# Second mixture-of-experts layer of a two-layer MetaFormer kernel: normalisation, routing and scatter spread over the first expert tiles

## The chip, the cores and the metric

One core of one Trainium2 chip. The metric is the device time of one execution in microseconds (us). All arithmetic is float32, with a few bf16 and float32r operands on TensorE.

## The reference, cut to what matters

The input is 4 x 32 x 32 tokens of 128 channels, 4096 tokens. Layer 0 is windowed attention and a mixture of experts; layer 1 is a whitening of the channels and a second mixture of experts. The change touches layer 1 alone:

```python
x = x + _L1_conv_ref(_ln_c(x), gamma, beta)     # whitening: one 128x128 matrix for all tokens
t = _to_tokens(x)
t = t + _L1_ffn_ref(_ln_t(t), router_w, router_b, w1, b1, wg, bg, wv, bv, w2, b2)

# _L1_ffn_ref
probs = jax.nn.softmax(xf @ router_w + router_b, axis=-1)
topk_p, topk_i = jax.lax.top_k(probs, 2)        # 2 of 8 experts for each token
h = einsum('td,edh->teh', xf, w1) + b1[None]
gated = silu(einsum('teh,ehf->tef', h, wg) + bg) * (einsum('teh,ehf->tef', h, wv) + bv)
y = einsum('tef,efd->ted', gated, w2) + b2
out = einsum('ted,te->td', y, gates)           # gates: topk_p at topk_i, 0 elsewhere
```

## The kernel before, in words

**Blocks.** The tokens are 8 blocks of 512 (four tiles of 128). In layer 1 each block goes through `white` (TensorE multiplies by the whitening matrix, L1225 to L1232; GpSimd adds a bias row to X, L595; VectorE adds the product, L891), `stats1` (VectorE's mean and variance, L811 to L817; GpSimd's power, L558), `rows` (VectorE L823; ScalarE writes the normalised rows twice into a row buffer, L723 and L726) and `turn` (TensorE transposes, L1240; ScalarE copies, L729). After each odd block `logits` (TensorE, L1247).

**Groups.** Two blocks make a unit of 1024 tokens. `route` (VectorE, L983 to L1003) takes the two best experts of each token, `gates` is ScalarE's exponential (L732), `place` (TensorE L1254 and L1256, VectorE L1005 to L1034) works out where each token goes, and `list` (VectorE, L1036 to L1068) makes the list of expert tiles that can start. `put` is an indirect DMA issued by GpSimd (L627): 128 rows go to their place in a table sorted by expert, the DRAM tensor `region`. A unit has 16 puts. The 71 expert tiles of the layer are cut in four groups of 8, 16, 16 and 31 (`MOE_GROUPS`); a group may be read when all puts of its unit have landed.

**Tiles.** SyncE waits at the head of each group for `sorted_in` (L489) and the list (L490), then fetches for each tile 128 rows (L506) and the row of the expert's bias (L509) into a ring of 16. Tile t then takes, at its own positions of the order: `xt`, transposes for two tiles together (TensorE L1264, ScalarE L738, VectorE L911); `up`, three 512-wide matmuls (L1282 to L1284), ScalarE's SiLU (L745), VectorE's product with the gate (L920); `ht`, transposes (L1289), ScalarE's copy (L750); `dn`, four matmuls (L1297) and VectorE's eviction (L927), which waits until the result of tile t - 4 has been written (L926); `out`, an indirect DMA issued by GpSimd (L613).

**The order.** No engine chooses: `second_layer` gives every step a position, `in_order` sorts by position and within one by the tuple `ORDER`, and every engine runs its part of the one sorted list `LAYER1`, each in order. Tile t has `up` at position TILE1 + t, `ht` one later, `dn` and `out` two later. `xt` of a pair stands one position ahead of its first `up`. Within one position `up`, `dn`, `out`, `xt`, `ht` come ahead of `rows`, `route`, `white`, `stats1`, `turn`, `logits`, `gates`, `place`, `list`, `put`. GpSimd's queue holds the puts, the outs, the bias adds of `white` and the powers of `stats1`. The bank of PSUM of a step comes from `bank_fills`; `white` takes banks 6 and 4 in turn, `dn` bank 4.

**Positions before.** All whitening (blocks 0 to 7) stands at 0 to 6.4, ahead of tile 0 at 8.5. So do the puts of units 0 and 1 and `route`, `place` and `list` of unit 2. `rows`, `turn` of blocks 6 and 7 stand at 12 to 15, unit 3's route at 17, its `place` and `list` at 18. The puts of units 2 and 3 go one to a tile, save four at position 8.

Of the kernel before, what the change touches and what calls it, by code (L numbers as in the profile page):

```python
# [18 lines left out]
BLOCKS = TOKENS // BLOCK  # L19
# [56 lines left out]
MOE_GROUPS = (8, 16, 16, 31)  # L76
# [16 lines left out]
for _name, _width in (("qk_bias", 4), ("v_bias", P), ("proj_bias", P), ("router0", E), ("router1", E),  # L93
# [24 lines left out]
COV_STEP = {"sum0": 0, "c_stats": 0, "yc": 1, "yturn": 2, "mean": 2, "cov": 3}  # L118


WHITE1 = (0, 1, 2, 3, 5, 5.4, 6, 6.4)
ROWS1 = (0.2, 1.2, 2.2, 3.2, 5.6, 5.7, 12, 13)
TURN1 = (1, 2, 3, 4, 6.6, 6.7, 14, 15)
ROUTE1 = (3, 4.3, 7, 17)
PLACE1 = (3, 4.3, 7, 18)
TILE1 = 8.5
PUT1 = {0: (3.5,) * 12 + (5.05,) * 2 + (5.2,) * 2,
        1: (5.8,) * 4 + (6.05,) * 4 + (6.45,) * 4 + (6.55,) * 4,
        2: (8,) * 4 + tuple(11 + n for n in range(12)),
        3: tuple(24 + n for n in range(16))}  # L130

ORDER = ("up", "Vm0", "Vm1", "O", "S", "J", "V0", "V1", "dn", "out", "xt", "ht",
         "a_y", "Kb0", "Kb1", "rows", "route", "white", "max", "sub", "J_add", "stats1", "a_stats", "Q_turn", "K_turn", "sum", "exp",
# [4 lines left out]
def tile_steps(layer, at):  # L138

    for t in range(TILES_MOE):  # L140
        T = layer * TILES_MOE + t
        if t % 2 == 0:
            yield at[t] - 1, "xt", layer * PAIRS_MOE + t // 2
        yield at[t], "up", T
        yield at[t] + 1, "ht", T
        yield at[t] + 2, "dn", T
        yield at[t] + 2, "out", T
# [31 lines left out]
def second_layer():  # L179

    for i in range(BLOCKS):
        b = BLOCKS + i
        yield WHITE1[i], "white", i
        yield WHITE1[i] + 0.1, "stats1", b
        yield ROWS1[i], "rows", b
        yield TURN1[i], "turn", b
        if b % 2:
            yield TURN1[i], "logits", b
    for u in range(len(MOE_GROUPS)):
        U = len(MOE_GROUPS) + u  # L190
        yield ROUTE1[u], "route", U
        yield ROUTE1[u], "gates", U
        yield PLACE1[u], "place", U
        yield PLACE1[u], "list", U
        for n in range(2 * UNIT):
            yield PUT1[u][n], "put", U * 2 * UNIT + n
    yield from tile_steps(1, [TILE1 + t for t in range(TILES_MOE)])

# [4 lines left out]

PAIRS_MOE = (TILES_MOE + 1) // 2
LAYER0, MIDDLE, LAYER1 = in_order(first_layer()), in_order(between()), in_order(second_layer())


# [38 lines left out]
def build(nc, x, const, halves, small, att_w, proj_w, w13, w2_0, w1gv, w2_1, gv_bias, b2, place, out):  # L246
    ctx = ExitStack()
    with ctx:
# [169 lines left out]

        def unit_rows(U):

            if U < len(MOE_GROUPS):
                return (rows_a, rowbuf[:, :, :].rearrange("p (j k) n -> p j k n", k=2), rows_a, rows_c)[U]
            return rows_b if U % 2 else rows_a
# [1014 lines left out]
```

## Time and profile before

| | us |
|---|---|
| three runs of the kernel: median | 927.54 |
| lowest, highest | 925.02, 934.43 |
| the profiled execution: its time | 927.54 |
| its span, first to last instruction | 925.7 |
| time around the span | 1.8 |
| layer 1 from its first `white` to its first `up` | 622.2 to 706.4 |
| its 71 tiles, first to last `up` | 706.4 to 897.0 |
| collecting the results and storing | 903 to 925.7 |

Times in the rows are microseconds from the start of the span. The engines are PE (TensorE matmuls), PEld (its weight loads), DVE (VectorE), ACT (ScalarE), POOL (GpSimd) and SPq (SyncE's queue). L613 is line 613 of the kernel. PEclk is the granted TensorE clock: 1.00 is 2.4 GHz, 0.50 is 1.2 GHz, and a mean over a stretch lies between.

### The profile page before, as it was taken

The page shows a single profiled execution, that of the slowest core. Times are in us where ns is not written, and L with a number is a line of the kernel's source. Part 1 is how long each engine was busy: PE and PEld are TensorE (multiplying, and loading weights), DVE is VectorE, ACT ScalarE, POOL GpSimd, SP SyncE. Part 2 cuts the span into 40 slices and gives each one's busy share as a digit, 9 for nine tenths or more (in the row PEclk, how much of TensorE's full clock was granted, in tenths as well). Part 3 has the DMA queues.
Part 4 walks back from the last instruction along what each step waited for, and adds up shares of the span by engine and source line. Part 5 has one row for each costly group of instructions (what it writes and reads, how often), then busy time and mean ns, then how long its engine had stood idle before and what let it go on. Part 6 is the DMA issues. An engine that isn't in the chain of part 4 may idle for free.

```text
span 925.7 us, 17267 instructions
## 1 busy us (share of the span) xinstructions
PE 641.8 (69%) x5696; PEld 448.8 (48%) x5696; DVE 450.1 (49%) x1258; ACT 349.4 (38%) x859; POOL 422.2 (46%) x417
## 2 busy tenths in 40 slices
PE   2778888888878575664988884885444667678770
PEld 1245555545445454553556553664333545556550
DVE  1576776955775343312334335647525352344434
ACT  1455655435343342332445442314123422234430
POOL 3354553554545255566233342102776445644440
PEclk9889999989888796777899997999676876899995
DMA  7000299996000111222323205000153413235307
GB/s 268 29 13 13 50 174 162 172 164 107 13 14 24 45 42 52 55 64 82 103 78 104 95 26 178 5 1 1 40 76 70 86 44 99 81 82 97 79 29 272
DMA packets 81206, 73.76 MB, mean 80 GB/s; under 512 B 9263, under 2 KB 70840, under 8 KB 80736
## 3 DMA queue, kind: packets, MB, share of 16 engines
q1 hardware_dynamic: 71792, 54.51, 28.1%
q0 software_dynamic: 8896, 17.47, 5.8%
q8 instruction: 49, 0.80, 0.4%
q10 hardware_dynamic: 432, 0.68, 0.2%
q14 instruction: 37, 0.30, 0.1%
HBM read 35.37 MB, written 38.16 MB: 79 GB/s over the span
## 4 chain that ended last, share of the span: by engine, by line
PE 27%; issue 15%; DVE 6%; POOL 4%; another core or an unknown queue 3%; ACT 3%; DMA 2%; POOLq 0%; DVEq 0%; ACTq 0%; SPq 0%
PE bank L1297 7%; PE bank L1282 5%; PE bank L1284 3%; PE bank L1283 3%; PE bank L1289 2%; POOL region L627 2%; PE bank L1330 2%; DMA fetched<-results 1%; POOL X L595 1%; DVE xl L914 1%; DVE X L961 1%; PE bank L1150 1%; PE bank L1264 1%; PE bank L1332 1%
## 5 line engine op out<-in xcount | busy, mean ns | idle before, releaser
L613 POOL DMA_INDIRECT results<-work,rowbuf x142 | 138.0, 972 | 198.5 <-ACT work L755 85.0
L920 DVE SCALAR_TENSOR_TENSOR work<-work,rowbuf,bank 128x256 f32<-128x256 f32 x142 | 68.2, 480 | 190.9 <-ACT work L745 147.4
L1282 PE MATMUL bank<-Wh,xl 128*128 x142 | 76.6, 539 | 87.2 <-DVE xl L914 36.2
L1297 PE MATMUL bank<-W,work 128*128 x568 | 103.2, 309 | 25.7 <-ACT work L750 11.4
L1297 PEld LDWEIGHTS bank<-W,work 128*128 128x128 f32 x568 | 90.9, 213 | 61.0 <-issue 52.4
L1150 PE MATMUL bank<-half 128*128 128x384 bf16 x484 | 106.0, 366 | 13.2 <-DVE X L891 8.5
L745 ACT ACTIVATE work<-bank 128x256 f32<-128x256 f32 x142 | 54.6, 384 | 147.7 <-PE bank L1284 79.3
L1282 PEld LDWEIGHTS bank<-Wh,xl 128*128 128x128 f32 x142 | 29.9, 211 | 109.9 <-issue 109.8
L627 POOL DMA_INDIRECT region<-rows_a,where x64 | 63.3, 989 | 22.3 <-issue 19.5
L1150 PEld LDWEIGHTS bank<-half 128*128 128x128 bf16 x484 | 50.5, 108 | 46.6 <-issue 15.9
L750 ACT ACTIVATE work<-bank 128x256 f32<-128x256 f32 x142 | 54.3, 382 | 25.1 <-PE bank L1289 10.3
L1215 PE MATMUL bank<-PT,Vm 64*32 64x64 f32 x2048 | 42.2, 223 | 30.0 <-issue 19.0
L1284 PE MATMUL bank<-Wl,xh 128*128 x142 | 61.8, 435 | 0.0
L1283 PE MATMUL bank<-Wh,xh 128*128 x142 | 61.5, 433 | 0.0
L1289 PE MATMUL bank<-C,work 128*128 128x128 f32 x284 | 59.9, 296 | 0.0
L710 ACT ACTIVATE PT<-bank 128x1024 f32<-128x1024 f32 x32 | 32.8, 1024 | 67.3 <-PE bank L1201 62.6
L1215 PEld LDWEIGHTS bank<-PT,Vm 64*32 64x32 f32 x2048 | 34.2, 110 | 47.0 <-issue 45.5
L558 POOL TENSOR_TENSOR rstd_m<-var_m,C 128x4 f32<-128x4 f32 x16 | 16.6, 1036 | 83.4 <-DVE var_m L817 83.4
L587 POOL TENSOR_TENSOR Sx<-Sx,srec 128x1024 f32<-128x1024 f32 x24 | 45.6, 1902 | 16.8 <-DVE srec L882 16.7
L1192 PE MATMUL bank<-Kbd,Q 32*64 32x256 f32 x512 | 46.5, 427 | 9.1 <-ACT Kbd L703 4.2
L865 DVE TENSOR_REDUCE smax<-bank 128x16 f32<-128x1024 f32 x32 | 38.4, 1201 | 14.9 <-PE bank L1192 14.8
L1289 PEld LDWEIGHTS bank<-C,work 128*128 128x128 f32 x284 | 39.9, 155 | 0.0
(230 smaller groups left out, 1231.0 us busy)
## 6 DMA issues: line engine op xcount, KB each, us to landing
region<-pad SPq DMA_DIRECT2D x16, 1040.0 KB
rowbuf<-region SPq DMA_DIRECT2D x142, 65.0 KB
fetched<-results SPq DMA_DIRECT2D x16, 512.0 KB, 4.5
spare<-w1gv_dram SPq DMA_DIRECT2D x8, 640.0 KB
spare<-b_dram SPq DMA_DIRECT2D x71, 64.0 KB
results<-work,rowbuf POOLq DMA_INDIRECT x142
work<-w_dram SPq DMA_DIRECT2D x8, 256.0 KB, 2.8
W<-w_dram SPq DMA_DIRECT2D x2, 1024.0 KB, 12.1
```

Of the source, the lines that this page charges most:

```text
L613: pool.indirect_dma_start(results[layer], bass.IndirectOffsetOnAxis(ap=at, axis=0), ysb[:, T % YRING, :], None, bounds_check=PAIRS - 1, oo ...
L627: pool.indirect_dma_start(region[layer], bass.IndirectOffsetOnAxis(ap=at, axis=0), unit_rows(U)[:, n // 2, n % 2, :], None, bounds_check=R ...
L745: act.activation(sg[:, i % 2, :], bank[:, b, 0:FF], ACT.Silu).then_inc(sg_sb, 1)
L750: act.activation(hT[:, i % 2, :], bank[:, b, 0:FF], ACT.Copy).then_inc(free("ht", i), 1)
L920: v.scalar_tensor_tensor(out=hh[:, i % 2, :], in0=sg[:, i % 2, :], scalar=rowbuf[:, i % RING, GATE_AT:GATE_AT + 1], in1=bank[:, b, FF:2 * FF],
L1150: nc.tensor.matmul(bank[:, b, 0:3 * P], before_b, half[:, :].bitcast(BF16), start=True, stop=True)
L1215: last = mm(bank[o:o + 32, b, w * WIN:(w + 1) * WIN], Vm[r, 2 * k + w, j, q * 32:(q + 1) * 32], PT[r, 4 * q + j, w * WIN:(w + 1) * WIN], s ...
L1282: mm(bank[:, b, :], low, wh, start=True, stop=False)
L1283: mm(bank[:, b, :], high, wh, start=False, stop=False)
L1284: mm(bank[:, b, :], high, wl, start=False, stop=True).then_inc(fill_done("up", i), 1)
L1289: last = nc.tensor.transpose(bank[:, b, ft * P:(ft + 1) * P], hh[:, i % 2, ft * P:(ft + 1) * P], ident)
L1297: last = mm(bank[:, b, 0:P], hT[:, i % 2, ft * P:(ft + 1) * P], W2[layer][:, bass.ds(experts[i] * FT + ft, 1), :].rearrange("p a n -> p (a ...
```

## The change

The eight tables of positions of layer 1 are replaced. Blocks 0 to 3 keep their positions. Blocks 4 to 7 move from ahead of the tiles into them: their `white` goes to 8, 10, 16 and 18, with one position between each of their own steps (`stats1`, `rows`, `turn`, `logits`). Unit 0's puts all stand at 4. Unit 1 is routed at 5, placed at 6, and its puts go two to a tile at 8 to 15. Unit 2 is routed at 16, placed at 17; its puts go two to a tile at 19 to 26. Unit 3 is routed at 24, placed at 25; its puts go one to a tile at 27 to 42. Tile 0 stands at 8 instead of 8.5. No instruction is added or taken away, no buffer or wait is changed in the code.

```diff
-WHITE1 = (0, 1, 2, 3, 5, 5.4, 6, 6.4)
-ROWS1 = (0.2, 1.2, 2.2, 3.2, 5.6, 5.7, 12, 13)
-TURN1 = (1, 2, 3, 4, 6.6, 6.7, 14, 15)
-ROUTE1 = (3, 4.3, 7, 17)
-PLACE1 = (3, 4.3, 7, 18)
-TILE1 = 8.5
-PUT1 = {0: (3.5,) * 12 + (5.05,) * 2 + (5.2,) * 2,
-        1: (5.8,) * 4 + (6.05,) * 4 + (6.45,) * 4 + (6.55,) * 4,
-        2: (8,) * 4 + tuple(11 + n for n in range(12)),
-        3: tuple(24 + n for n in range(16))}
+HEAD1 = {0: 0, 1: 1, 2: 2, 3: 3, 4: 8, 5: 10, 6: 16, 7: 18}
+ROUTE1 = (3, 5, 16, 24)
+TILE1 = 8
+PUT1 = {0: (4,) * 16, 1: tuple(8 + n // 2 for n in range(16)), 2: tuple(19 + n // 2 for n in range(16)),
+        3: tuple(27 + n for n in range(16))}
...
     for i in range(BLOCKS):
-        b = BLOCKS + i
-        yield WHITE1[i], "white", i
-        yield WHITE1[i] + 0.1, "stats1", b
-        yield ROWS1[i], "rows", b
-        yield TURN1[i], "turn", b
+        b, s, gap = BLOCKS + i, HEAD1[i], 1 if i >= 4 else 0
+        yield s, "white", i
+        yield s + gap + 0.1, "stats1", b
+        yield s + 2 * gap + 0.2, "rows", b
+        yield s + 1 + 3 * gap, "turn", b
         if b % 2:
-            yield TURN1[i], "logits", b
+            yield s + 1 + 4 * gap, "logits", b
     for u in range(len(MOE_GROUPS)):
-        U = len(MOE_GROUPS) + u
-        yield ROUTE1[u], "route", U
-        yield ROUTE1[u], "gates", U
-        yield PLACE1[u], "place", U
-        yield PLACE1[u], "list", U
+        U, s = len(MOE_GROUPS) + u, ROUTE1[u]
+        yield s, "route", U
+        yield s, "gates", U
+        yield s + (u > 0), "place", U
+        yield s + (u > 0), "list", U
```

## Rows read from the trace of the kernel before

**Rows 1.** Busy time of each engine by stretch: start:end, length, then engines with instructions
```profile
core 0: us, PE busy (x) PEld busy (x) DVE busy (x) ACT busy (x) POOL busy (x), PEclk, DMA share, GB/s
650.00:706.00 56.00, 22.53 (x132) 17.72 (x132) 27.50 (x132) 10.60 (x22) 41.66 (x43) 0.68 0.29 58
706.00:814.00 108.00, 75.05 (x355) 57.96 (x355) 40.14 (x125) 37.29 (x94) 58.59 (x62) 0.79 0.34 77
```

**Rows 2.** The same of L1282 alone, one for each tile: its count is tiles
```profile
706.30:732.50 26.20, 4.33 (x8) 1.75 (x8) 0.85 0.58 99
732.50:751.80 19.30, 2.53 (x4) 1.00 (x4) 0.73 0.20 49
751.80:814.30 62.50, 12.04 (x20) 4.75 (x20) 0.78 0.28 76
814.30:897.50 83.20, 18.96 (x39) 7.33 (x39) 1.00 0.35 77
```

**Rows 3.** Timeline, POOL's puts (L627) and SyncE's fetches (L506): start, length
```profile
650.16 1.06 POOL L627 DMA_INDIRECT region<-rows_a,where  x1 [0.18 <-issue]
...
674.16 0.98 POOL L627 DMA_INDIRECT region<-rows_a,where  x1 [0.30 <-issue]
...
678.02 0.34 SPq L506 DMA_DIRECT2D rowbuf<-region  x1
...
703.54 0.97 POOL L627 DMA_INDIRECT region<-rows_b,where  x1 [0.30 <-issue]
...
707.27 0.33 SPq L506 DMA_DIRECT2D rowbuf<-region  x1
```

**Rows 4.** Timeline of layer 0's first fetches and the transposes that wait for them
```profile
315.12 5.13 SPq L506 DMA_DIRECT2D rowbuf<-region  x9
...
317.68 0.48 PE L1264 MATMUL bank<-C,rowbuf 128*128 128x128 f32 x1 [0.21 <-DMA rowbuf<-region]
```

**Rows 5.** Timeline of VectorE: end of unit 1's list, unit 3's route and list
```profile
668.29 0.16 DVE L1068 CAST todo<-exp_f 1x16 int32<-1x16 f32 x1
...
734.62 0.22 DVE L990 TENSOR_TENSOR lg<-bank,S 128x64 f32<-128x64 f32 x1
...
748.12 0.17 DVE L1068 CAST todo<-exp_f 1x31 int32<-1x31 f32 x1
```

**Rows 6.** Timeline of one whitening block at the low clock
```profile
669.41 0.69 DVE L891 TENSOR_TENSOR X<-X,bank 128x512 f32<-128x512 f32 x1 [0.96 <-remote]
...
670.16 2.10 PE L1150 MATMUL bank<-half 128*128 128x384 bf16 x6 [4.85 <-DVE X L891]
...
672.05 1.55 PE L1231 MATMUL bank<-matrices,Wh 128*128 128x128 f32 x8
```

**Rows 7.** Layer 0: one stretch of outs (8), of puts (13), and two outs
```profile
340.00:378.20 38.20, 7.77 (x8) 0.70 0.19 51
...
340.00:378.20 38.20, 12.84 (x13) 0.70 0.19 51
...
345.05 0.98 POOL L613 DMA_INDIRECT results<-work,rowbuf  x1 [0.31 <-issue]
...
348.89 0.97 POOL L613 DMA_INDIRECT results<-work,rowbuf  x1 [0.30 <-issue]
```

**Rows 8.** Timeline of VectorE's L823, beside a bias add of GpSimd and alone
```profile
632.02 1.22 DVE L823 SCALAR_TENSOR_TENSOR nmr_m<-mv_m,rstd_m 128x4 f32<-128x4 f32 x1 [1.13 <-POOL rstd_m L558]
...
636.46 0.16 DVE L823 SCALAR_TENSOR_TENSOR nmr_m<-mv_m,rstd_m 128x4 f32<-128x4 f32 x1 [1.12 <-POOL rstd_m L558]
```

**Rows 9.** Timeline: `up` of tiles 0, 19, 35 and 70 of layer 1
```profile
706.37 0.79 PE L1282 MATMUL bank<-Wh,xl 128*128 x1 [6.52 <-DVE xl L911]
...
770.63 0.48 PE L1282 MATMUL bank<-Wh,xl 128*128 x1
...
820.15 0.48 PE L1282 MATMUL bank<-Wh,xl 128*128 x1
...
896.97 0.49 PE L1282 MATMUL bank<-Wh,xl 128*128 x1 [0.67 <-DVE xl L911]
```

## The prediction

> **What bounds the kernel now.** I read first the busy time by stretch, then the count of `up` by stretch, then the timelines of GpSimd and SyncE. Layer 1 has three regimes. From 650 to 706 us GpSimd is busy 41.7 of 56 us and TensorE 22.5 [rows 1]; GpSimd's puts and outs follow each other every 1.28 us (three take 3.84 [rows 7]), so with the gap of about 0.3 us behind each it is in truth hardly ever free. There it issues the 32 puts of units 0 and 1, from 650.16 to 703.54, with the bias adds and powers of blocks 4 to 7 among them [rows 3], and the first tile waits behind all that, at 706.37 [rows 9]. From 706 to 814 the tiles run beside 32 puts and the rest of the routing: the 32 tiles take 26.2, 19.3 and 62.5 us, that is 3.28, 4.83 and 3.13 us each, at a granted clock of 0.85 to 0.73 [rows 2]. From 814 on nothing but tiles is left: 39 in 83.2 us, 2.13 us each at the full clock of 2.4 GHz [rows 2]. So each put, whitening block or route that sits between tiles costs something, and the end is set by the time at which the last of them is over and by how many tiles are then left.
>
> **What is moved.** The work is the same; only the order of every queue changes. I follow one marker, the start of `up`, through five stretches.
>
> 1. *First tile.* The head of the layer is as before up to unit 0's first put at 650.16. Now all 16 follow each other: the last starts at 650.16 + 15 x 1.28 = 669.4, not at 674.16. From the last put of a unit to the first fetch passed 3.86 us (674.16 to 678.02) and 3.73 us (703.54 to 707.27) [rows 3]; from the first fetch to the transposes of the second tile, which `xt` needs too, 2.56 us (315.12 to 317.68) [rows 4]. Unit 1's list, ahead of the first tile on VectorE, ends at 668.45 [rows 5] and isn't in the way. 669.4 + 3.9 + 2.6 = 675.8; for the transposes, two copies and their hand-overs I add 2.7 by estimate (between 1.5 and 4). First `up` at 678.5, 27.9 us ahead of 706.37. That is the whole gain.
>
> 2. *Tiles 0 to 7.* The nearest row is the same eight tiles, with two blocks' `rows` and `turn`, one `logits` and puts beside them: 26.2 us [rows 2]. To this comes, first, `white` and `stats1` of blocks 4 and 5. One block holds TensorE for 3.4 us at the low clock (670.16 to 673.60) and VectorE for 0.7 us [rows 6], and then VectorE's statistics. Behind them wait, on TensorE, the next tile's `up` and `dn` (for block 5 `dn` wants the same bank 4, which is free only after GpSimd's bias add and VectorE's add), on VectorE the next L920. Ends: nothing, if all of it lies in time that TensorE waits for GpSimd anyway, and 5.5 us a block, if none does. I take 4.5, as the queues are in order and no second tile is ready to fill in: 9 us. Second, a new gate. Unit 1's puts are now between the tiles, two behind each out, the last at position 15; `xt` of tiles 8 and 9 stands at the same position and reads what they wrote. TensorE stands from `dn` of tile 5 until: its end and eviction (1 us), out, put 30 (2 x 1.28), then from the start of put 31 3.8 + 2.6 = 6.4 us. Sum 10 us. Behind `xt` wait `ht` of tile 6, `logits` of block 5 and every later tile. The floor of this wait is 6.4 us, should GpSimd be ahead, which it can't be, as out 5 needs `dn` 5. 26.2 + 9 + 10 = 45.2; tile 8 at 723.7. Before it was at 732.5: of the 27.9 us, 8.8 are left. The 12 puts here cost GpSimd 15 us, which the 45 cover.
>
> 3. *Tiles 8 to 10.* Here stand `white` of blocks 6 and 7 and unit 2's route, place and list. Unit 3's took VectorE from 734.62 to 748.3 in among tiles [rows 5], and the four tiles around it took 19.3 us against 4 x 3.13 = 12.5 [rows 2]: 6.8 us for a route between tiles. It was free of this before, since unit 2 was routed while nothing but GpSimd mattered. 3 x 3.13 + 6.8 + 2 x 4.5 = 25.2; tile 11 at 748.9. Bounds: 16 (both blocks hidden) to 31.
>
> 4. *Tiles 11 to 18.* Unit 2's 16 puts, two to a tile, and unit 3's route. GpSimd alone needs 3 x 1.28 = 3.84 us a tile, 30.7 for eight. The route adds up to 6.8: 37.5. The nearest stretch with this mixture is in layer 0: 8 outs and 13 puts around a route took 38.2 us [rows 7], with three puts more 42. I take 40; tile 19 at 788.9. Before, tile 19 started at 770.6 [rows 9].
>
> 5. *Tiles 19 to 34*, one put each, as from 751.8 to 814.3 before: 16 x 3.13 = 50.0, tile 35 at 838.9. *Tiles 35 to 70* without puts: 35 steps of 2.13, 74.7. Last `up` at 913.6.
>
> Before, the last `up` is at 896.97 [rows 9], and what follows (last outs, sums, stores) is untouched. The change costs 16.6 us. On the profiled execution's 927.54 us (span 925.7 and 1.8 around it), which is also the median of the three runs, that is 944.1: slower by 1.8%. In sum: 28 us earlier to start, then 9 + 10 + 9 + 7 us more for blocks, gate and route inside the tiles, and the rest from 16 puts moved between tiles, which also put off the point at which only tiles are left from tile 32 to tile 35.
>
> What I cost at nothing: SyncE's queue (it waits for the puts and waits again for nothing else), the two ScalarE table loads of a route (in the 6.8), the whitening's first four blocks, and the second and third gate. Unit 2's last put is at position 26 and `xt` of tile 24 at 31, five tiles of 3.13 us for 6.4 us. Unit 3's is at 42 and `xt` of tile 40 at 47: five tiles of 2.13 = 10.6 us for out-to-transposes of some 10. That cover is thin; without it the loss is up to 5 us.
>
> **A rule against the trace.** Beside a bias add of GpSimd one L823 took 1.22 us, alone 0.16 [rows 8]. The Trainium skill (SBUF — State Buffer, "Who interferes with whom") says that a VectorE instruction with two inputs in SBUF is blocked by a GpSimd instruction reading SBUF, for its whole length. By that rule the three bias adds now amid tiles could each hold VectorE for their 1.27 us, 3.8 us together, and the sum would be 948; L920, L911 and L927 read PSUM for one input and would not be held, so by the rows I leave the sum at 944.
>
> **The rivals.**
> - *Hidden in GpSimd's cadence, not slower but faster.* With two puts a tile GpSimd needs 3.84 us while a tile alone needs TensorE only 2.13; blocks and routes could lie in that difference. Place: stretches 2 to 4. GpSimd after put 15: a bias add, 16 puts, six outs, two powers, a second bias add, 33 us from 670.6, and 6.4 + 2.7 behind: tile 8 at 713. Then 3 x 3.13 + 6.8 = 16.2, 8 x 3.84 = 30.7, 50.0, 74.7: last `up` at 884.6, 12.4 us early, 915 us. It decides if outs never wait for `dn`. For it: 1.28 us steadily from 650 on. Against it: with one put a tile, GpSimd's 2.56 us, a tile took 3.13 already [rows 2], so it does wait.
> - *No change.* Blocks are hidden (18 us less), but the gate makes TensorE lose the clock and something is not made up: up to 927. For it: a clock of 0.68 from 650 to 706 shows room on TensorE [rows 1]. Against: TensorE's order is fixed, it can't use that room for other tiles.
> - *Worse, gates of units 2 and 3 bite as well.* If GpSimd is two tiles late (results may be up to four tiles late, L926), each costs 3 to 7 us, and a block 5.5: 960.
>
> **How the numbers follow.** A measurement of this kernel tells about 1% (9 us) from no change. Forecast, 935 to 957 us: 0.57. Worse, above: 0.18. No change: 0.14. Faster: 0.11. The range leaves out most of the faster case and the tail of the worse one: 926 to 964; the forecast's own is 935 to 957. Faster by over 1% (under 918.3): 0.11; within 1%: 0.14; slower: 0.75.
>
> **What would show it.** First `up` of layer 1 near 678; tile 8 at 715 to 732 with TensorE idle for about 10 us before its L1264, released by the fetch; VectorE's unit 2 route amid tiles 8 to 10; tile 19 later than 771 and tile 35 later than its 820.15 before [rows 9]; the last puts beside tiles 33 and 34; 2.13 us a tile behind. The forecast is wrong if tile 19 starts before 771, or if GpSimd's idle time between put 15 and put 63 is below 25 us (at 944 it is some 50).

## The result, and the profile after

The changed kernel takes 967.14 us (median of four runs, 962.99 to 967.79) against 930.98 (four runs, 925.02 to 934.52): a ratio of 1.0385, 95% interval 1.0314 to 1.0458. The forecast was 944.1 in a range of 926 to 964. Slower was forecast at 0.75 and came; the size, 36.2 us, is 2.2 times the 16.6 of the forecast. Executions fall into a fast and a slow state: ratios compare fast ones alone, and the profiled execution of the changed kernel (976.7 us) was a slow one and isn't among its four.

The profiled execution of the changed kernel has a span of 974.9 us, and its layer 1 begins 15.0 us later than before's though nothing ahead of it was changed. So I compare marks counted from the first bias add of layer 1's `white` on GpSimd: 622.2 before, 637.2 after. The same kernel profiled once more (run e12_changed_again) has the same marks within 1.6 us; the kernel before, profiled again (e14_before_again), agrees within 1.2 us up to tile 19 and ends 5.7 us later. Differences of less than some 6 us at the last mark therefore mean little.

| `up` of tile, us from the first bias add | 0 | 8 | 11 | 19 | 35 | 70 |
|---|---|---|---|---|---|---|
| before | 84.2 | 110.4 | 122.0 | 148.5 | 198.0 | 274.8 |
| forecast | 56.3 | 101.5 | 126.7 | 166.7 | 216.7 | 291.4 |
| after | 61.4 | 113.1 | 135.6 | 172.0 | 229.8 | 309.0 |

At tile 8 the change is 2.7 us behind, at tile 70 34.2. Its head start of 22.8 us is gone by tile 8, and another 31.5 us are lost behind that.

Busy time by stretch of the kernel after (start:end, length, engines with instructions, granted clock, DMA share, GB/s). The stretches answer to [rows 1]:
```profile
666.00:698.00 32.00, 5.72 (x31) 5.02 (x31) 9.61 (x46) 3.60 (x9) 21.14 (x22) 0.50 0.22 55
698.00:750.00 52.00, 27.42 (x133) 21.35 (x133) 11.39 (x41) 13.38 (x32) 21.03 (x21) 0.73 0.17 50
750.00:858.00 108.00, 66.06 (x325) 52.66 (x324) 46.57 (x170) 32.43 (x77) 54.95 (x57) 0.78 0.32 64
858.00:946.00 88.00, 69.53 (x379) 53.38 (x379) 36.63 (x96) 34.88 (x96) 40.71 (x43) 0.94 0.34 76
```
The same of `up` alone (L1277, before's L1282; all lines below the tables stand five lower); it answers to [rows 2]:
```profile
698.50:750.20 51.70, 4.77 (x8) 1.85 (x8) 0.73 0.17 49
750.20:777.80 27.60, 2.23 (x4) 0.90 (x4) 0.71 0.45 58
777.80:858.40 80.60, 12.74 (x20) 4.99 (x20) 0.81 0.28 66
858.40:946.70 88.30, 19.81 (x39) 7.73 (x39) 0.94 0.34 76
```
The first eight tiles take 51.7 us, not 26.2, the next four 27.6, not 19.3, and the twenty after them 80.6, not 62.5. In the first of these stretches TensorE is busy 27.4 of 52 us and GpSimd 21.0: both wait for each other. Timeline around tile 8 (start, length, and in brackets the idle time before and what ended it):
```profile
734.47 0.35 DVE L922 SCALAR_TENSOR_TENSOR work<-spare,rowbuf,bank 128x128 f32<-128x128 f32 x1 [0.57 <-remote]
735.60 0.97 POOL L608 DMA_INDIRECT results<-work,rowbuf  x1 [1.20 <-DVE work L922]
736.88 0.97 POOL L622 DMA_INDIRECT region<-rows_b,where  x1 [0.30 <-issue]
738.16 0.97 POOL L622 DMA_INDIRECT region<-rows_b,where  x1 [0.30 <-issue]
741.80 0.33 SPq L501 DMA_DIRECT2D rowbuf<-region  x1
745.31 0.45 PE L1259 MATMUL bank<-C,rowbuf 128*128 128x128 f32 x1 [14.31 <-DMA spare<-b_dram]
747.04 3.42 PE L1242 MATMUL bank<-S,work 128*128 128x8 f32 x16
750.32 0.77 PE L1277 MATMUL bank<-Wh,xl 128*128 x1
753.97 0.97 POOL L608 DMA_INDIRECT results<-work,rowbuf  x1 [14.84 <-DVE work L922]
```
This is the forecast gate, read downwards: tile 5's eviction, its `out`, the last two puts of unit 1, 3.6 us to the fetch, 3.5 us to the transposes. TensorE has then stood 14.31 us, and GpSimd in turn stands 14.84 us until the next `out`. It is the only such gate: in the waits of TensorE (us in all, times, longest) from 686 to 760 the first row stands, from 752 to 947 the second.
```profile
PE bank L1259 <- DMA spare<-b_dram: 35.4, 4, 18.0
```
```profile
PE bank L1259 <- DMA spare<-b_dram: 0.6, 1, 0.6
```
What follows shows on GpSimd. From put 15 to put 63 it was busy 82.56 of 139.5 us before and 89.10 of 184.5 after. Its waits in those stretches, first before:
```profile
POOL results L613 <- DVE work L927: 29.9, 10, 5.7
POOL rstd_m L558 <- DVE var_m L817: 2.2, 1, 2.2
```
then after:
```profile
POOL results L608 <- DVE work L922: 45.3, 11, 14.8
POOL rstd_m L553 <- DVE var_m L812: 20.8, 2, 14.8
```
So GpSimd is idle 95 us in place of 57: 15 more behind `dn`'s evictions and 19 more behind the statistics of blocks that are now amid tiles. Its last put goes out at 813.65 before and 869.83 after, 191.5 and 232.6 from the first bias add:
```profile
813.65 0.97 POOL L627 DMA_INDIRECT region<-rows_b,where  x1 [0.30 <-DVE work L927]
```
```profile
869.83 0.97 POOL L622 DMA_INDIRECT region<-rows_b,where  x1 [0.30 <-DVE work L922]
...
946.25 0.49 PE L1277 MATMUL bank<-Wh,xl 128*128 x1 [0.67 <-DVE xl L906]
```
From there to the last `up` it is 76.4 us; before, 83.3 to 896.97 [rows 9]. So the last put is 41.1 us later, of which 6.9 come back behind it, since three tiles fewer are then left.

### The profile page after: what moved, and what is told of

Read it like the earlier page. It is cut to its first block, busy times and chain, and to the rows that moved or that the text cites. A ratio compares the mean times of both kernels' runs of the same rounds, so it can differ in the third digit from the quotient of the medians.

```text
span 974.9 us, 17268 instructions
## 1 busy us (share of the span) xinstructions
PE 661.1 (68%) x5696; PEld 465.0 (48%) x5696; DVE 450.5 (46%) x1258; ACT 351.3 (36%) x861; POOL 422.3 (43%) x417
## 3 DMA queue, kind: packets, MB, share of 16 engines
q1 hardware_dynamic: 71792, 54.51, 27.4%
## 4 chain that ended last, share of the span: by engine, by line
PE 24%; issue 19%; DVE 5%; DMA 4%; ACT 3%; another core or an unknown queue 3%; POOL 3%; SPq 1%; POOLq 0%; ACTq 0%; DVEq 0%
PE bank L1292 6%; PE bank L1277 4%; PE bank L1279 3%; PE bank L1278 3%; PE bank L1284 2%; PE bank L1325 1%; DMA fetched<-results 1%; PE bank L1259 1%; DVE xl L909 1%; DVE X L956 1%; DMA results<-work,rowbuf 1%; PE bank L1327 1%; DMA spare<-b_dram 1%; PE bank L1145 1%
## 5 line engine op out<-in xcount | busy, mean ns | idle before, releaser
L915 DVE SCALAR_TENSOR_TENSOR work<-work,rowbuf,bank 128x256 f32<-128x256 f32 x142 | 68.1, 480 | 203.0 <-ACT work L740 145.8
L1277 PE MATMUL bank<-Wh,xl 128*128 x142 | 78.1, 550 | 100.0 <-DVE xl L909 37.1
L1292 PEld LDWEIGHTS bank<-W,work 128*128 128x128 f32 x568 | 94.3, 218 | 55.0 <-issue 45.1
L1292 PE MATMUL bank<-W,work 128*128 x568 | 104.8, 314 | 21.8 <-ACT work L745 13.6
L1145 PE MATMUL bank<-half 128*128 128x384 bf16 x484 | 109.9, 376 | 9.2 <-DVE work L922 6.3
L1277 PEld LDWEIGHTS bank<-Wh,xl 128*128 128x128 f32 x142 | 30.4, 214 | 121.9 <-issue 121.9
L1145 PEld LDWEIGHTS bank<-half 128*128 128x128 bf16 x484 | 52.1, 112 | 44.7 <-issue 16.6
L1259 PE MATMUL bank<-C,rowbuf 128*128 128x128 f32 x142 | 31.0, 296 | 43.9 <-DMA spare<-b_dram 36.0
L1187 PE MATMUL bank<-Kbd,Q 32*64 32x256 f32 x512 | 48.5, 432 | 10.7 <-ACT Kbd L698 4.1
```

Source lines behind the costliest of these rows:

```text
L915: v.scalar_tensor_tensor(out=hh[:, i % 2, :], in0=sg[:, i % 2, :], scalar=rowbuf[:, i % RING, GATE_AT:GATE_AT + 1], in1=bank[:, b, FF:2 * FF],
L1145: nc.tensor.matmul(bank[:, b, 0:3 * P], before_b, half[:, :].bitcast(BF16), start=True, stop=True)
L1277: mm(bank[:, b, :], low, wh, start=True, stop=False)
L1292: last = mm(bank[:, b, 0:P], hT[:, i % 2, ft * P:(ft + 1) * P], W2[layer][:, bass.ds(experts[i] * FT + ft, 1), :].rearrange("p a n -> p (a ...
```

## The experiments

None leaves out or changes a part of the computation; all move steps. "After with" starts from the changed kernel, "before with" from the kernel before. Unless a sentence says otherwise, marks are those of the table, each from one profile.

**The gate: unit 1's puts.** Run e1_puts_ahead, after with all of unit 1's puts ahead of the tiles; e2_one_tile_ahead, with each one position earlier:
```diff
-1: tuple(8 + n // 2 for n in range(16))
+1: (7,) * 16                              # e1_puts_ahead
+1: tuple(7 + n // 2 for n in range(16))   # e2_one_tile_ahead
```


> The changed kernel with unit 1's 16 puts all at position 7, ahead of the tiles, and nothing else moved. Theory (the gate: TensorE waits at the transposes of tile 8 for puts that stand between the tiles): the idle time of some 14 us before L1259 of tile 8 goes, but out 0 now waits behind 16 puts (to about 21 us after put 15), so 9 us come back at tiles 1 and 2; net 10 to 14 us less than the changed kernel's 967, so about 955. Rival (GpSimd's total work sets the time, and 80 puts and outs cost the same wherever they stand): within 3 us of 967. Second rival (the held-back outs cost more than the gate): over 970.

> The changed kernel with unit 1's puts one position earlier each (7 to 14 instead of 8 to 15), so that the last put stands one tile ahead of the transposes that read it. Gate theory: one tile's work of TensorE (3 to 5 us) moves into the wait, so 962 to 964. Rival (GpSimd's total): 967. Rival (the wait is the fetch's latency and doesn't depend on where put 31 stands): 967, and the same idle time before L1259.

e1: 962.53 against 939.81, ratio 1.0262 (1.0175 to 1.0349). First `up` comes 4.4 us later than after (65.8), as the second fetch is held up more than there (see *First tile* below), tiles 0 to 7 take 39.3 in place of 51.7, and the last `up` is at 300.7, 8.3 us earlier. Tile 8's transposes have no wait ahead of them:
```profile
728.51 0.38 PE L1259 MATMUL bank<-C,rowbuf 128*128 128x128 f32 x2
730.65 0.48 PE L1277 MATMUL bank<-Wh,xl 128*128 x1
```
e2: 965.23, ratio 1.0263 (1.0193 to 1.0333), last `up` at 305.7, and TensorE waits 10.10 us ahead of tile 8's transposes in place of 14.31, as one tile's work has moved into the wait. By the times e1 and e2 are level, the marks differ by 5.0. The gate is real, but taking it away gives back a quarter of the loss by the marks, a third by the ratios.

**Blocks 4 and 5.** Run e3_blocks45_ahead, after with both ahead of tile 0; e4_both, that with e1's puts:
```diff
-HEAD1 = {0: 0, 1: 1, 2: 2, 3: 3, 4: 8, 5: 10, 6: 16, 7: 18}
+HEAD1 = {0: 0, 1: 1, 2: 2, 3: 3, 4: 5, 5: 6, 6: 16, 7: 18}
-gap = 1 if i >= 4 else 0
+gap = 1 if i >= 6 else 0
```


> The changed kernel with blocks 4 and 5 whitened, normalised and turned at 5 to 7, ahead of tile 0, all else as changed (the gate too). Theory (a block between tiles costs about 4.5 us and hides before tile 0, as TensorE waits there for the fetch anyway): first up later by 0 to 2 us, tile 8 about 9 us earlier, so 956 to 959. Rival (blocks lie in time in which TensorE waits for GpSimd, so they are free where they are): 967 or up to 5 us more, as the first tile is late.

> e1 and e3 together: unit 1's puts at 7 and blocks 4 and 5 ahead of the tiles. If gate and blocks are separate prices that add up: 967 - 12 - 10 = about 945. If they hide each other (either one fills the same wait): 953 to 956, no better than the better of e1 and e3.

e3: 978.71, ratio 1.0425 (1.0369 to 1.0481); last `up` at 313.2. e4: 963.27, ratio 1.0254 (1.0174 to 1.0334); 298.1. e3, for which 956 to 959 was expected, is no faster than the changed kernel: its first `up` is 11.2 us later, tiles 0 to 7 take 43.0, and the gate again holds TensorE:
```profile
743.80 0.45 PE L1259 MATMUL bank<-C,rowbuf 128*128 128x128 f32 x1 [13.37 <-DMA spare<-b_dram]
```
From e1 to e4 tiles 0 to 7 fall from 39.3 to 29.4 us, 9.9 less (9 had been taken for the two blocks), but the first `up` comes 6.8 later and the times of the two are level. The blocks' price amid tiles is real and so is their price ahead of them; net they cost nothing that was measured.

**Unit 2's route.** Run e5_route2_ahead, e4 with unit 2 routed, placed and listed ahead of tile 0 again:
```diff
-ROUTE1 = (3, 5, 16, 24)
+ROUTE1 = (3, 5, 7.2, 24)
+PLACE1 = (3, 6, 7.4, 25)
-yield s + (u > 0), "place", U
+yield PLACE1[u], "place", U
...
```


> e4 with unit 2's route, place and list also ahead of tile 0 (7.2 and 7.4 instead of 16 and 17). I measure from layer 1's first bias add on GpSimd to the last up: 274.8 us before, 309.0 changed, 298.1 in e4; and tile 8 to 11, 11.6 before, 22.5 changed, 21.8 in e4. Theory A (the route chunk amid tiles costs 7 us and more, since VectorE's 10 us can't be shared): tile 8 to 11 falls to 13 to 15, tile 0 is 5 to 10 us later but hidden behind unit 1's puts, last up at 291. Rival (what leaves the tiles comes back ahead of tile 0): 296 to 300.

954.69 against 938.79, ratio 1.0155 (1.0085 to 1.0224); last `up` at 290.8, 7.3 earlier than e4. `up` by stretch in e4, then in e5; the second row of each is tiles 8 to 10:
```profile
705.20:734.60 29.40, 5.43 (x8) 2.29 (x8) 0.68 0.31 65
734.60:756.40 21.80, 1.75 (x3) 0.66 (x3) 0.81 0.42 75
```
```profile
709.00:738.10 29.10, 4.93 (x8) 1.99 (x8) 0.68 0.34 71
738.10:749.20 11.10, 1.47 (x3) 0.56 (x3) 1.00 0.49 92
```
Three tiles take 11.1 us in place of 21.8, and TensorE's granted clock there is the full 2.4 GHz. Ahead of the tiles the route costs 4.1 us. By ratio this is a quarter of the loss, 1.0254 to 1.0155, though the two intervals overlap.

**Blocks 6 and 7.** Run e6_white67_ahead, e4 with `white` and `stats1` of both ahead of tile 0 (as before the change); e7_both_ahead, that and e5:
```diff
+w = {6: 6.3, 7: 6.6}.get(i, s)
-yield s, "white", i
-yield s + gap + 0.1, "stats1", b
+yield w, "white", i
+yield w + 0.1, "stats1", b
```


> e4 with white and stats1 of blocks 6 and 7 ahead of tile 0 (6.3 and 6.6; their rows and turn stay at 18 to 22), unit 2's route stays at 16. Theory B (the whitening blocks are the dear part, some 5 us each between tiles): tile 8 to 11 falls from 21.8 to about 15, last up at 289 to 291. If the route is the dear part (theory A): 295 to 298. Rival (comes back ahead of tile 0): 298.

> e5 and e6 together: what is left of the change is unit 2's puts two to a tile at 19 to 26, unit 3's route at 24 and puts at 27 to 42, rows and turn of blocks 6 and 7 at 18 to 22, and unit 1's puts behind the blocks. If all that was lost behind tile 8 (31 us) is blocks 6 and 7 and the route: last up at 275 to 281. If the later and denser puts of units 2 and 3 carry part of it: 285 to 290.

e6: 966.57, ratio 1.0236 (1.0127 to 1.0346), last `up` 300.4. e7: 952.76, ratio 1.0125 (1.0059 to 1.0191), last `up` 292.0. Against e4 and e5, where the blocks lie amid tiles, that is 2.3 and 1.2 us later: nothing was won. In e6 tiles 8 to 10 did fall from 21.8 to 11.6 us, but tile 8 came 8.5 us later. With the route away as well (e7) they take 5.8.

**Unit 0's puts.** Run e8_before_puts0, before with all of them at one position:
```diff
-0: (3.5,) * 12 + (5.05,) * 2 + (5.2,) * 2
+0: (3.5,) * 16
```


> The kernel before with one part of the change alone: unit 0's 16 puts all ahead of block 4's bias add (3.5), instead of 12 ahead and four among blocks 4 and 5. If only GpSimd's total counts ahead of tile 0: the same within 3 us (last up 274.8). If VectorE's part of blocks 4 and 5 is delayed by the four puts and sets unit 2's route: 3 to 5 us slower. In no case faster by more than 2.

940.33, ratio 1.0009 (0.9966 to 1.0053): no difference. This part of the change is free.

**The later puts of units 2 and 3.** e7 still lacks 17.2 us to before's mark. What differs is where these puts stand, and besides that unit 3's route (24, not 17), the `rows` and `turn` of blocks 6 and 7 (18 to 22, not 12 to 15) and unit 1's puts, which stand behind the bias adds of the blocks. Run e9_before_late_puts, before with the change's positions for them; e13_before_late_puts3, with unit 3's alone; e11_before_dense3, with unit 3's two to a tile and so ending eight tiles earlier:
```diff
-2: (8,) * 4 + tuple(11 + n for n in range(12))
+2: tuple(19 + n // 2 for n in range(16))   # e9_before_late_puts
-3: tuple(24 + n for n in range(16))
+3: tuple(27 + n for n in range(16))        # e9_before_late_puts, e13_before_late_puts3
+3: tuple(24 + n // 2 for n in range(16))   # e11_before_dense3
```


> The kernel before with one part of the change alone: unit 2's puts two to a tile at 19 to 26 and unit 3's one to a tile at 27 to 42 (before: four at 8, then one to a tile at 11 to 22 and 24 to 39). Blocks, routes and unit 1 stay ahead of the tiles. Measured from layer 1's first bias add: tile 8 at 110, as before; put 63 at 191.5 and last up at 274.8 before. New theory (the end is the time of put 63 plus the tiles left, and places between tiles that GpSimd passes without a put are lost): tiles 8 to 11 in 9 to 11 us, tiles 11 to 19 in 34 instead of 26.5, put 63 at 204 to 210, last up at 284 to 288, 940 to 945 as a time on the scale on which before is 931. Rival (the lost time is all in gate, blocks and route, where the puts stand doesn't matter): last up at 272 to 277, no change.

> The kernel before with unit 3's 16 puts two to a tile at 24 to 31 instead of one to a tile at 24 to 39. Before: tiles 16 to 32 in 50.5 us, last up at 274.8. Two puts and an out need GpSimd 3.84 us, one and an out 2.56, none 2.17 by TensorE: 8 x 3.84 + 8 x 2.17 = 48, so 2 us faster if GpSimd is never held up; if the lockstep costs 0.6 us a tile more, as it does with one put (3.13 instead of 2.56), 53, so 2 to 3 us slower. Either way within 1% in time.

> The kernel before with unit 3's puts alone at 27 to 42 instead of 24 to 39; unit 2's stay. Measured from layer 1's first bias add: before 274.8 (first profile), e8 281.6, e9 (both units late) 293.4. If the end is the time of put 63 plus the tiles left, three more tiles run beside a put (3.13 instead of 2.17 us each): 3 us over before, 278 to 284, and unit 2's two to a tile carry the rest of e9. If unit 3's position carries all of it: 290 to 294.

e9: 953.19, ratio 1.0147 (0.9982 to 1.0312, so wide that the time alone would not tell it from no change); its last `up` is at 293.4, later than the 284 to 288 expected, 18.6 later than in before's first profile and 12.9 later than in its second. e7, built from the other side, has 292.0. The loss lies in tiles 11 to 18, which run beside unit 2's puts; `up` in that stretch before, then in e9:
```profile
744.10:770.60 26.50, 5.02 (x8) 1.95 (x8) 0.79 0.22 59
```
```profile
743.20:781.20 38.00, 5.96 (x8) 2.40 (x8) 0.63 0.13 42
```
In e8, e11, e13 and e14, where unit 2's puts stand as before, this stretch takes 26.8 to 28.4 us; in the changed kernel 36.4. Waits of GpSimd in e9 from put 15 to put 63, and its last put:
```profile
POOL results L613 <- DVE work L927: 51.4, 15, 9.8
```
```profile
835.73 0.97 POOL L627 DMA_INDIRECT region<-rows_b,where  x1 [0.30 <-issue]
```
GpSimd has nothing to put from tile 0 to tile 10, waits for each `dn`, and has the 16 puts still to do when two fall on each tile. e13: 941.73, ratio 0.9986 (0.9937 to 1.0035), last `up` at 282.3, so unit 3's three positions cost nothing that the time shows, and by difference the loss is unit 2's. e11: 946.76, ratio 1.0093 (1.0045 to 1.0141), last `up` 282.0. Its `up` by stretch, tiles 16 to 23 with two puts each in the second row:
```profile
719.80:777.40 57.60, 10.08 (x16) 4.13 (x16) 0.78 0.36 71
777.40:811.50 34.10, 5.66 (x8) 2.25 (x8) 0.70 0.37 90
811.50:838.80 27.30, 5.94 (x11) 2.31 (x11) 0.87 0.30 76
838.80:916.00 77.20, 17.26 (x36) 6.77 (x36) 1.00 0.28 71
```
4.26 us a tile beside two puts (GpSimd's own floor is 3.84), 2.48 without. Ending the puts early alone is thus no gain either: their last `up` is 104.5 us behind the last put, since more tiles are left.

**Going back in part.** Run e10_e7_early_puts2, e7 with unit 2's puts as before; e15_spread_evenly, an attempt at a version that beats both: e5 with blocks 6 and 7 at 9 and 11, unit 3 routed at 17, and one put to every tile from tile 0 on:
```diff
-2: tuple(19 + n // 2 for n in range(16))
+2: (8,) * 4 + tuple(11 + n for n in range(12))   # e10_e7_early_puts2
+2: tuple(8.5 + n for n in range(16))             # e15_spread_evenly
-3: tuple(27 + n for n in range(16))
+3: tuple(24 + n for n in range(16))              # e15_spread_evenly
```


> e7 with unit 2's puts where the kernel before has them (four at 8, one to a tile at 11 to 22). e7 has tile 8 at 113.2, tile 19 at 154.7, put 63 at 214.2, last up at 292.0. New theory: tiles 11 to 19 fall from 35.7 to 28 to 31 us, put 63 stays at position 42 but comes 5 to 8 us earlier, last up at 284 to 287. Rival (unit 3's route and the turns of blocks 6 and 7 at 18 to 25 set this stretch): 290 to 293.

> An attempt at a kernel better than both: from e5 (unit 1's puts, blocks 4 and 5 and unit 2's route ahead of tile 0), with blocks 6 and 7 at 9 and 11, unit 3's route at 17, its list at 18, and one put to every tile from 0 to 31 (unit 2 at 8.5 to 23.5, unit 3 at 24 to 39). If late puts and the late routes were the loss and blocks amid tiles cost next to nothing, as e5 and e7 say: tile 8 at 105 to 108, last up at 270 to 276, time 0.99 to 1.0 of before. If an early start of the tiles is worth nothing as such, since outs and puts share GpSimd: 280 to 285, 1.0 to 1.01.

e10: 965.15, ratio 1.0244 (1.0128 to 1.0360), last `up` at 302.2: slower than e7, against what my theory of the late puts asked for. Tile 11 is 9.8 us later than in e7 (ten more puts are issued between tile 0 and it), the stretch from there to put 63, which stands at position 42 in both, only 3.4 us shorter (91.9 against 95.2). e15: 957.62, ratio 1.0204 (1.0129 to 1.0278), last `up` at 291.0. It has tile 8 at 119.1, 13.4 later than e5, and wins back 10.4 from tile 8 to 35. Neither is better than the kernel before, and no run was by more than the noise.

**The same kernels again.** Run e12_changed_again is the changed kernel, e14_before_again the kernel before, both unedited.

> The changed kernel itself, for a second profile: layer 0's stretch was longer by 15 us in the first. Last up at 306 to 312 from layer 1's first bias add (309.0 in the first profile), ratio to before 1.03 to 1.045.

> The kernel before itself, for a second profile. Last up between 274.8 and 282 from layer 1's first bias add; time ratio 1 within 0.5%. If it is near 281, the two profiles of the changed kernel (309.0 and 308.7) stand 27 us behind the typical one and not 34.

e12: 975.00 against 941.17, ratio 1.0408 (1.0279 to 1.0537), last `up` at 308.7. e14: 945.07 against 942.89, ratio 1.0073 (1.0027 to 1.0119) of a kernel to itself: a ratio under 1% says nothing here, e11's included. Its last `up` is at 280.5, and e8, e11 and e13 have 281.6, 282.0 and 282.3, so before's first profile (274.8) was an early one: by the marks the usual loss is nearer 28 us than 34.

## Why the prediction was right in direction and short by half

By last marks the loss of 34.2 us divides, along the chain of kernels from the changed one: gate 8.3 (e1), blocks 4 and 5 2.6 (e4), unit 2's route 7.3 (e5), and 16.0 left, or 10.3 against before's second profile; e9 has a loss of that size, 12.9 to 18.6, from the late puts alone. Each of these is from single profiles of which two of one kernel can differ by 5.7 us, so the 2.6 is no more than noise. The ratios point the same way (1.0385, 1.0262, 1.0254, 1.0155, and e9's 1.0147), but most steps between them are smaller than their intervals. e10 shows that the parts don't simply add.

The steps of the prediction that failed are sizes in its sum. The largest are the latency from the first fetch to the transposes in stretch 1 (2.6 forecast, 6.7 measured), the gate in stretch 2 (10, and 14.3), and stretch 5: tiles 19 to 34 (50.0, and 57.8) and tiles 35 to 39, which were priced as free of puts (10.7, and 14.2).

- *First tile.* 22.8 us earlier, not 27.9. The last put of unit 0 stands at 48.2, not 47.2. The first fetch comes 4.9 us behind it (685.39 to 690.27), not 3.9, and the second tile's transposes 6.7 behind the first fetch (at 697.01), not 2.6; from there to `up` it was 1.6, not 2.7. That 2.6 came from layer 0 [rows 4], whose fetches carry no bias row and stand closer together. Timeline of SyncE's queue and GpSimd after:
```profile
690.27 0.01 SPq L501 DMA_DIRECT2D rowbuf<-region  x1
690.54 0.98 POOL L622 DMA_INDIRECT region<-rows_b,where  x1 [0.30 <-issue]
691.01 0.72 SPq L504 DMA_DIRECT2D spare<-b_dram  x1
691.82 0.98 POOL L622 DMA_INDIRECT region<-rows_b,where  x1 [0.31 <-issue]
693.15 0.70 SPq L501 DMA_DIRECT2D rowbuf<-region  x1
```
and before:
```profile
678.02 0.34 SPq L506 DMA_DIRECT2D rowbuf<-region  x1
678.56 0.34 SPq L509 DMA_DIRECT2D spare<-b_dram  x1
678.63 1.04 POOL L558 TENSOR_TENSOR rstd_m<-var_m,C 128x4 f32<-128x4 f32 x1 [2.19 <-DVE var_m L817]
679.13 0.33 SPq L506 DMA_DIRECT2D rowbuf<-region  x1
```
  The fetches are 2.9 us apart in place of 1.1. Of the 17 profiles, in the four in which GpSimd issues puts beside these fetches they stand 2.9, 2.9 (the changed kernel twice), 7.0 (e1) and 3.5 us (e2) apart; in the other 13, where it issues none beside them, 1.1. At the gate, with no put beside it, the same kernel has 1.1 again, and 4.6 us from the first fetch to the second tile's transposes (741.80 to 746.35). So the delay goes with the puts of unit 1, which now follow those of unit 0 at once, beside the fetches of unit 0's tiles; what in the chip makes it stays open.
- *Tiles 0 to 7*: 51.7, not 45.2. The blocks' 9 us held (9.9, e1 to e4). The gate was mis-sized, 14.3 against 10: put 31 to transposes took 7.15, not 6.4, `out` 5 began 1.1 us behind the start of its eviction, and that eviction began 3.5 us behind TensorE's end (730.99 to 734.47), since ScalarE's copy of block 5's `turn`, the next tile's SiLU and its L915 stood ahead of it in the queues.
- *Tiles 8 to 10*: 22.5, not 25.2. Taking the route out (e5) gives back 10.7 us there, taking blocks 6 and 7 out (e6) 10.2, both together 16.1, against a forecast of 6.8 + 9 = 15.8. So each alone costs more than was forecast and part of that is shared; and the three tiles without either took 5.7 us (e7), not the 3 x 3.13 of the forecast.
- *Tiles 11 to 34*: 36.4 and 57.8, not 40 and 50.0: 4.2 more. The boundary was wrong, as unit 3's list ends beside tile 19 (TensorE's next `up` at 817.48, 8.2 us behind the one at 809.24), and the second stretch was priced by a row without it. That row was also from one profile: before's tiles 19 to 34 took 49.5 us in it and 55.0 in the second.
- *Tiles 35 to 70*: 79.3, not 74.7. From tile 40 on they take 2.17 us each, but 35 to 39 2.85, not 2.13. The kernel before has 2.35 for the same five. `up` of these five before, then after:
```profile
820.10:831.80 11.70, 2.42 (x5) 0.94 (x5) 1.00 0.53 125
```
```profile
867.00:881.20 14.20, 2.71 (x5) 1.05 (x5) 0.88 0.34 80
```
  GpSimd runs behind its positions: put 63 goes out at 869.83, when tile 35 has begun (866.99), though its position is that of tile 34. The five tiles take 13.3 to 16.1 us in all 12 profiles with unit 3's puts at 27 to 42, and 11.7 in all five whose puts end at 39 or 31.

*The clock.* The granted clock explains little of this. Tiles 8 to 10 took 22.5 us at 0.65 after and 21.8 at 0.81 in e1 and e4; tiles 35 to 39 took 14.4 at the full clock in e1 and e5, and 11.7 at the full clock before.

So the sizes failed and not the path: of five stretches four are 4 to 7 us too small, 17.6 us in sum. Head start lost at a gate, then a route amid tiles, then two puts to a tile, is what the marks show. The condition named in the forecast came (tile 19 at +172.0 against +148.5; GpSimd idle 95 us, forecast 50), and the 50 lay below even the 57 of the kernel before. What the expectation of e3 left out is that a block must be paid ahead of the tiles as well; the prediction had that in its 27.9.

*The rivals.* Hidden in GpSimd's cadence fell: it wanted tile 8 at +91, and it came at +113, with GpSimd waiting 45 us for `dn`. No change fell with it: the blocks aren't hidden in either stretch in which one of the runs takes them out (9.9 and 10.2 us). The gates of units 2 and 3, which were to give 960, did not bite: TensorE waited 0.6 us for fetches after tile 8. The time (967, against 960) came near that rival's by luck, not by its mechanism.

*The rule on the shared port.* One VectorE instruction with two inputs in SBUF beside a bias add, in the timeline after:
```profile
754.64 1.82 DVE L991 SCALAR_TENSOR_TENSOR lg<-chosen,lg 128x64 f32<-128x64 f32 x1
755.09 1.28 POOL L590 TENSOR_TENSOR X<-X,brow 128x512 f32<-128x512 f32 x1
```
The same line takes 0.22 us at its other places; here it takes 1.82 and ends 0.09 us behind the bias add. The Trainium skill (SBUF — State Buffer, "Who interferes with whom") has a VectorE instruction with two inputs in SBUF contend with a GpSimd instruction that reads SBUF. This row agrees in that. It does not show which held which: VectorE's instruction starts 0.45 us ahead of the bias add, and by the same section issue order decides who blocks. What it cost in the sum, forecast at up to 3.8 us, no run set apart.

## What to carry to other kernels

In a kernel whose engines run fixed orders, price a moved step at both places: what it costs where it goes, and what it no longer costs where it was; only the difference counts, and of the 10 us that a pair of blocks or a route cost among the tiles, 4 to 9 had been paid ahead of them. Then look for the last item of the scarce queue, here the last put on GpSimd: the end was 76 to 82 us behind it in every kernel that had it at position 42, so here what left that engine idle early and crowded late was not won back; ending the puts early was no gain either (e11). And price a latency in the stage in which it will stand: from the first fetch to the second tile's transposes it took 2.6 us in layer 0, 4.6 in layer 1 with a bias row behind each fetch, and 6.7 with puts beside them as well.

## What was not expected of the hardware

- SyncE's first two fetches stood 2.9 to 7.0 us apart where GpSimd issued puts beside them (four profiles) and 1.1 us apart where it did not (13).
- Beside two puts a tile took 4.26 us (e11), 0.42 over GpSimd's own 3 x 1.28.
- The same kernel's tiles 24 to 35 took 30.2 us in one profile and 34.2 in another, with nothing changed; a forecast from one profile carries that.
